# Sigmoid with its own sum, q and k rows padded by one element, and an earlier second gather in the state stage

### Which function is being tuned?

```python
# layer 0, on the group-normed x of shape (4, 192, 128, 128)
qkv = einsum('bchw,oc->bohw', x, qkv_w)
qkv = conv3x3_depthwise(qkv, qkv_dw_w)
q, k, v = split(qkv, 3, axis=1)                      # each 4 heads x 48 channels x 16384 pixels
q, k = q / norm(q), k / norm(k)
g = relu(einsum('bchw,oc->bohw', x, gate_w1) + gate_b1)
g = sigmoid(einsum('bchw,oc->bohw', g, gate_w2) + gate_b2)
dynamic_k = floor(48 * mean(g))                      # mean over all four images
attn = einsum('bhcn,bhdn->bhcd', q, k) * temperature # 48 x 48 for each head
# layer 1, on the group-normed x after layer 0: for each channel a scan over the pixels
k, v = x @ Wk.T, x @ Wv.T
no = maximum(o, u + k_t); A = exp(o - no); Bw = exp(u + k_t - no)
y_t = (A * p + Bw * v_t) / (A * q + Bw)              # once forward, once backward; p, q, o are the state
```

### Which lines change?

The sigmoid's activation writes its sum through its accumulator output, VectorE's pass and its semaphore go, and those who waited for the pass wait for the sigmoid. Tile `ot` gets rows of 129 elements of which 128 are used; ScalarE's copies write by rows. In the state stage GpSimd issues the gathers of the first two pairs ahead of its blanking, no longer waits for the next pair's gather to land before it makes the low parts of this one, and leaves half of the blanking of `drr` to VectorE. A schedule of the statistics is written with a new constant EARLY.

```diff
-    SEEN = AHEAD + NJ
+    EARLY = NX - NJ - AHEAD
+    def seen_after(n):
+        return min(n + 1 + AHEAD + NJ + min((n + 1) // 4, EARLY), N)
...
             def gate_logits(n):
                 pe.wait_ge(act_out, evacuated(max(k for k in of_step[n] if tasks[k][1] == "g"))[0])
-                wait(pe, sum_done, n // 2)
+                wait(pe, sig_done, n // 2)
...
-                nc.scalar.activation(pz[:, :], pz[:, :], ACT.Sigmoid, bias=b2[:, 0:1]).then_inc(sig_done, 1)
+                nc.scalar.activation(pz[:, :], pz[:, :], ACT.Sigmoid, bias=b2[:, 0:1],
+                                     accum_out=gs[:, n // 2:n // 2 + 1]).then_inc(sig_done, 1)
...
-            def gate_sum(n):
-                dve.wait_ge(sig_done, n // 2 + 1)
-                wait(dve, sum_done, n // 2)
-                nc.vector.tensor_scalar(pz[:, :], pz[:, :], 0.0, None, ALU.max, ALU.add,
-                                        accum_out=gs[:, n // 2:n // 2 + 1]).then_inc(sum_done, 1)
...
-                if n % NJ == NJ - 1 and n < OWN:
+                if n % NJ == NJ - 1 - EARLY and n < OWN:
                     scaled_weights(n // NJ + 1)
-                if n + SEEN < N:
-                    reduce(n + SEEN)
+                for k in range(seen_after(n - 1), seen_after(n)):
+                    reduce(k)
...
-                if n >= 3 and n % 2:
-                    gate_sum(n - 2)
...
-        ot = st.sb("ot", [128, NTR, CPG, W])
+        ot = st.sb("ot", [128, NTR, CPG, W + 1])
...
-            return ot[:, triple % NTR, part * GC:(part + 1) * GC, :]
+            return ot[:, triple % NTR, part * GC:(part + 1) * GC, 0:W]
...
-                    nc.scalar.activation(rows[:, PB * bank:PB * bank + PB, :].rearrange("p c w -> p (c w)"), po[k % NBANK][:, :],
+                    nc.scalar.activation(rows[:, PB * bank:PB * bank + PB, :], by_row(po[k % NBANK][:, :]),
                                          ACT.Copy).then_inc(copied, 1)
...
+    FAR = NCH // 2
...
-            gather_tiles(nc, xg[:, 0], rows, idx[:, 0], loaded[0])
+            for m in range(2):
+                gather_tiles(nc, xg[:, m], rows, idx[:, m], loaded[m])
             nc.gpsimd.memset(plain(decr[:, :]), 0.0).then_inc(blanked, 1)
-            nc.gpsimd.memset(plain(drr[:, :, :]), 0.0).then_inc(blanked, 1)
+            nc.gpsimd.memset(plain(drr[:, 0:FAR, :]), 0.0).then_inc(blanked, 1)
             for m in range(NP):
-                if m + 1 < NP:
-                    wait(pool, beside, 2 * m)
-                    wait(pool, low, 2 * m)
+                if 0 < m and m + 1 < NP:
+                    pool.wait_ge(beside, 2 * m)
+                    pool.wait_ge(low, 2 * m)
                     gather_tiles(nc, xg[:, (m + 1) % 2], rows, idx[:, m + 1], loaded[(m + 1) % 2])
-                    pool.wait_ge(loaded[(m + 1) % 2], 32 * ((m + 1) // 2 + 1))
                 pool.wait_ge(loaded[m % 2], 32 * (m // 2 + 1))
...
-            act.wait_ge(blanked, 2)
+            act.wait_ge(blanked, 3)
...
+            nc.vector.memset(plain(drr[:, FAR:NCH, :]), 0.0).then_inc(blanked, 1)
             nc.vector.memset(sums[:, :, :, :], 0.0).then_inc(cleared, 1)
...
-            dve.wait_ge(blanked, 1)
+            dve.wait_ge(blanked, 3)
```

More of the change, by code:

```diff
@@ L156, in normed_pointwise @@
         stored = [st.sem(f"stored{k}") for k in range(NU)]
-        high, low_p, low_v, product, act_out, dve_out, z_done, sig_done, sum_done = map(
-            st.sem, ("high", "low_p", "low_v", "product", "act_out", "dve_out", "z_done", "sig_done", "sum_done"))
+        high, low_p, low_v, product, act_out, dve_out, z_done, sig_done = map(
+            st.sem, ("high", "low_p", "low_v", "product", "act_out", "dve_out", "z_done", "sig_done"))
         reduced, stats, averaged, rooted, shifted, ready, main_ready, biased, blanked = map(
@@ L213, in _ @@
                     store(n, e)
-            sp.wait_ge(sum_done, N // 2)
+            sp.wait_ge(sig_done, N // 2)
             sp.dma_start(gate_sums.rearrange("a (q n) -> (a q) n", q=4), gs[0:128:32, :]).then_inc(gsum_stored, 16)
@@ L526, in _ @@
                         nc.vector.tensor_scalar(target(k), bank(k), column(k), None, ALU.add).then_inc(dve_out, 1)
-                if n >= 3 and n % 2:
-                    gate_sum(n - 2)
-                if n % NJ == NJ - 1 - AHEAD and n < OWN:
+                if n % NJ == NJ - 1 - AHEAD - EARLY and n < OWN:
                     channel_moments(n // NJ + 1)
-                if n % NJ == NJ - 2 and n < OWN:
+                if n % NJ == NJ - 2 - EARLY and n < OWN:
                     group_variance(n // NJ + 1)
-            gate_sum(N - 1)
 def depthwise_and_scores(nc, u, dww, turned_w, temperature, d, attn_d):
```

### Where does the old version spend its time?

How to read it: one execution, slowest core, us unless ns; L and a number is a source line. 1 busy time by engine, 2 the same in 40 slices (tenths; PEclk the granted TensorE clock), 3 DMA queues, 4 the chain that set the end, 5 groups by cost and what they waited for, 6 DMA issues and landing times. The chain is left out here.

```text
span 1973.7 us, 24739 instructions; the slowest of 8 cores (1947.3 to 1973.7 us)
## 1 busy us (share of the span) xinstructions
PE 1454.8 (74%) x9196; PEld 1035.2 (52%) x9196; DVE 1527.7 (77%) x1647; ACT 882.3 (45%) x1813; POOL 416.8 (21%) x306
## 2 busy tenths in 40 slices
PE   0789999999499999989467766876584566226666
PEld 0455567777399999989434342222463454212222
DVE  5888856554399999999599964667685999778882
ACT  1576754544167566562355430000321566645552
POOL 1466622121000000000233300000543554410000
PEclk9998989999799999999588886987796878657888
DMA  9555525554777768584899969996413332253431
GB/s 294 170 181 202 180 87 176 181 181 174 195 195 208 188 177 215 138 233 128 185 225 250 257 161 214 292 308 212 116 66 116 122 125 106 96 192 112 144 128 64
DMA packets 254097, 345.10 MB, mean 175 GB/s; under 512 B 16788, under 2 KB 181849, under 8 KB 253845
## 3 DMA queue, kind: packets, MB, share of 16 engines
q1 hardware_dynamic: 153465, 245.38, 41.9%
q10 hardware_dynamic: 88320, 55.59, 10.1%
q0 software_dynamic: 12192, 42.54, 7.8%
HBM read 216.96 MB, written 126.49 MB: 174 GB/s over the span
## 5 line engine op out<-in xcount | busy, mean ns | idle before, releaser
L735 PE MATMUL dw_p<-dw_it,dw_tt 128*128 128x128 f32 x2688 | 312.0, 280 | 42.1 <-DVE dw_tt L634 23.7
L735 PEld LDWEIGHTS dw_p<-dw_it,dw_tt 128*128 128x128 f32 x2688 | 309.8, 196 | 44.6 <-issue 24.6
L228 POOL TENSOR_TENSOR np_xs<-np_xt,np_xs 128x1024 fp32r<-128x1024 f32 x64 | 171.3, 2680 | 297.6 <-ACT np_xs L350 169.8
L634 DVE TENSOR_TENSOR dw_tt<-dw_mask,dw_tw 128x6192 f32<-128x6192 f32 x28 | 217.6, 7775 | 20.0 <-DMA dw_tw<-in_turned_w 15.4
L849 DVE SCALAR_TENSOR_TENSOR dw_vo<-dw_vi,dw_wv,dw_vo 128x1024 f32<-128x1024 f32 x128 | 183.4, 1441 | 3.2
L1017 PE MATMUL bc_p<-bc_z,bc_wc 128*32 128x256 f32 x2304 | 141.6, 412 | 59.8 <-DVE bc_z L1076 50.0
L1076 DVE STREAM_TRANSPOSE bc_z<-bc_xp 128x1536 f32<-128x1536 f32 x56 | 157.7, 2904 | 11.1 <-DMA bc_xp<-d 11.0
L917 POOL DMA_DIRECT2D bc_xp<-d x80 | 43.6, 553 | 564.1 <-POOLq L51 432.9
L1212 PE MATMUL ap_p<-ap_vt,ap_pw 96*96 96x512 f32 x256 | 137.8, 702 | 32.7 <-DMA ap_xt<-in_x 32.6
L1017 PEld LDWEIGHTS bc_p<-bc_z,bc_wc 128*32 128x32 f32 x2304 | 81.5, 118 | 120.0 <-DVE bc_z L1076 52.9
L400 DVE BATCH_NORM_STATS2 np_bn<-np_xt 128x6 f32<-128x512 f32 x192 | 119.9, 679 | 21.9 <-DMA np_xt<-in_x_tiles 21.9
(11 more groups left out here) (402 smaller groups left out, 3210.3 us busy)
## 6 DMA issues: line engine op xcount, KB each, us to landing
np_xt<-in_x_tiles SPq DMA_DIRECT2D x64, 768.0 KB, 4.5
u<-np_ut SPq DMA_DIRECT2D x32, 1024.0 KB, 4.3
d<-dw_ot ACTq DMA_DIRECT2D x28, 1024.0 KB, 9.0
dw_it<-u SPq DMA_DIRECT2D x54, 512.0 KB, 7.4
bc_xp<-d SPq DMA_DIRECT2D x100, 144.0 KB, 7.0
bc_xp<-d POOLq DMA_DIRECT2D x48, 288.0 KB, 7.8
t<-bc_xt ACTq DMA_DIRECT2D x16, 768.0 KB, 7.7
ap_vt<-d SPq DMA_DIRECT2D x16, 768.0 KB, 20.4
```

The source lines that it names most:

```text
L228: nc.gpsimd.tensor_tensor(xs[:, n % NS, 1, 0:3:2, :], tile_of(n)[:, 0:3:2, :], plain(xs[:, n % NS, 0, 0:3:2, :]), ALU.subtract).then_inc(l ...
L634: nc.vector.tensor_tensor(tt[:, n % NT, :, :].rearrange("p m (y i) -> p m y i", i=3), mask[:, :].rearrange("p (a y i) -> p a y i", a=1, i= ...
L735: last = mm(po[k % NBANK][:, c * W:(c + 1) * W], tt[:, n % NT, 3 * at + dx, 0:H], it[:, n % 2, at, dx:dx + W], start=dx == 0, stop=dx == 2 ...
```

### How fast was the old version?

| | before |
|---|---|
| time, median of 3 runs | 1978.13 us (1978.07 to 2013.3) |
| profiled execution, its own time | 1975.45 us |
| its span on the slowest core | 1973.7 us |
| TensorE busy | 1454.8 us (74%) |
| VectorE busy | 1527.7 us (77%) |
| ScalarE busy | 882.3 us (45%) |
| GpSimd busy | 416.8 us (21%) |
| mean granted TensorE clock, core 0 | 0.866 of full speed |

### What did the forecast say?

Three barrier-closed stages were taken as bounded by TensorE (gate, depthwise) and mostly VectorE (state); 16 + 22 + 4 = 42 us off 1978, say 40, gave 1938 us, range 1914 to 1962.

### Did it help?

New time over old: 0.9658, so faster.

| | before | changed |
|---|---|---|
| time, median of 4 runs | 1995.72 us (1978.07 to 2056.98) | 1911.39 us (1908.80 to 2002.66) |
| the runs that the ratio compares | 1978.07, 1978.13 | 1908.80, 1910.26, 1912.53 |
| ratio | | 0.9658, 95% interval 0.9630 to 0.9686 |
| span of the profiled execution | 1973.7 us | 1908.5 us |
| TensorE busy | 1454.8 us | 1412.4 us |

The ratio leaves out executions in which the cores of one die ran at a lower clock; 1978 us is therefore the number to set beside 1910. The change takes about 68 us off, 3.4%, where 40 us were forecast; 1910 lies just under the range's lower end of 1914.

The account below looks back on a forecast made before the run.

Parts of the forecast that it names:

- Gate stage, forecast 16 us: Gate stage: TensorE's 14.5 us of waits for VectorE's pass over the sigmoid's output go, plus a little clock: 16 us.
- a little clock: Gate stage: added to the 14.5 us of waits to reach 16 us, as products ran slower after a long wait.
- ScalarE had room: Gate stage: ScalarE has room, when TensorE waits for it instead of VectorE; no size of its own.
- Depthwise stage, forecast 22 us: Depthwise stage: padding takes each of four heads' score products from 20 to 14 us, 24 us, less some for loads: 22.
- floor of 42 ns: Depthwise score products: by columns alone 48/128 of 113 ns, or 42 ns an instruction; the estimate used was 55.
- The 2 us that were taken off for loads: Depthwise stage: loads that then show take a little off the 24 us, leaving 22.
- VectorE would have less to do than TensorE: Depthwise stage: VectorE, freed by some 40 us, has less to do than TensorE and doesn't limit the stage.
- State stage, forecast 4 us: State stage: about 1 us won at the start, later pairs held by VectorE's 9.6 us in 10.3; at most 5, counted 4.
- the early gather: State stage start: TensorE waited 6.49 us for first low parts, but weights were split only at 1402.4: about 1 us.
- The strongest way to the other side: Depthwise stage: each scattered element costs, not the stride; padding brings nothing, its store holds loads longer; total 1960 us.

### Why the prediction had the direction right and the size too small

The forecast was 1938 us, measured were 1910: 40 us were expected, about 68 came (ratio 0.9658, 0.9630 to 0.9686). The main cause is the padding of the q and k rows from 512 to 516 bytes: alone it took the kernel to 0.9817 of its time and its stage from 437.0 to 402.3 us, because TensorE's reads of 48 elements 512 bytes apart had been slow and had slowed VectorE and ScalarE beside them. The sigmoid's sum alone gave 0.9887, and the rest is the state stage. Every stage ends with a barrier and gained by itself, so the three add up: 20.1, 32.5 and 10.6 us.

*Gate stage, forecast 16 us.* The step was: TensorE's 14.5 us of waits for VectorE's pass over the sigmoid's output end, and a little clock, 1.5 us, comes back. Measured 20.1 us, and with this edit alone 18.4. The wait was rightly named, since it is gone from the trace, but both terms were mis-sized. In the stretch in which only gate products run, TensorE's idle time fell by 11.8 us and not by 14.5 (18.2 to 6.4 us), because its waits for the next image's statistics grew from 2.3 to 4.8 us. Its busy time for practically the same products fell by 7.9 us where 1.5 had been counted (169.3 to 161.4 us, granted clock 0.93 and 0.96). The forecast also left out VectorE's load. With the pass still made but awaited by nobody, the stage took 499.7 us: TensorE's busy time was as low (161.6 us), but its waits for statistics in the stretch were 9.9 us. So about two thirds of the gain come from the wait, clock included, and 5 to 6.5 us from VectorE being free earlier for the next image's statistics. VectorE was busy for 157 of 187.5 us there, so what was queued behind the pass came later, also where no one waited for the pass itself. That ScalarE had room for the accumulator reads (0.19 us, 32 times) held.

*Depthwise stage, forecast 22 us.* The step was: TensorE sets the end, the 512-byte stride is what makes the score products of one of the four heads take 20 us, and with it gone they take 14. Measured 12.2 us a head in the mean, 47.5 ns an instruction, against a floor of 42 ns that the forecast had worked out from columns and then raised to 55 on a guess. Four heads at 19.5 us in the mean before (77.9 / 4) and 12.2 after (48.6 / 4) are 29 us, nearly all of the stage's 30 us on the slowest core. TensorE's clock was at 1.00 during the products in both kernels, so it is no rival here. The 2 us that were taken off for loads that would then show did not come: the waits for loads were 18.4 us before and 18.1 after. So the mechanism was right, and the term of the sum was too small by a third (22 of 32.5 us). That VectorE would have less to do than TensorE there and not limit the end held as well: in the changed kernel it waits 27.1 us for ScalarE's root of the norms, which it hardly did before.

*State stage, forecast 4 us.* This step failed. It took VectorE's 9.6 us of busy time in the 10.3 us period of a pair of pixel chunks as work that would stay, and so allowed at most 5 us. Measured 10.6 us. Part of that busy time was no work: a 64-row subtraction that ran while GpSimd made its low parts took 1.67 us, where it takes 0.69 undisturbed. These collisions were the smaller part, though: with the wait put back into the changed kernel they were 2 us in all, and the stage lost 9.7. The pace was set by GpSimd's own chain: issue two gathers (2.2 us), stand idle for them to land (4.4 us), make two low parts (3.0 us), and only then issue the next. With the wait out, a turn took 8.2 us, all of it work of VectorE, which had no idle time between pairs any more, and the stage fell from 103.9 to 93.3 us. The wait alone does it: with only the wait taken out of the old kernel the stage took 94.2 us, with it put back into the changed one 103.0. The forecast looked at the early gather and put it at about 1 us, and no more than that is left to it, too little to tell from nothing; the later `wait_ge` that the diff deletes was priced through a bound that did not hold. TensorE's wait for GpSimd's low parts was read as a matter of the stage's start (6.49 us), while the trace of the kernel before has it again and again (16.6 us in six waits).

On the collision, the Trainium skill, page "SBUF — State Buffer", section "Who interferes with whom", says that a VectorE instruction with two SBUF inputs contends with a GpSimd instruction that reads SBUF; the 1.67 us beside 0.69 agree.

*The strongest way to the other side* was that each scattered element costs, whatever the stride, so that padding brings nothing. At 516 bytes and at 544 bytes a head takes 12 us, at 512 it took 20, with the same number of scattered elements: it did not hold. Nor did the store of the padded rows slow the loads: TensorE waited 18.1 us for them after 18.4.

The Trainium skill, page "SBUF — State Buffer", section "Specifications (TRN2)", gives 16-byte cache lines that want two hits each for full bandwidth. By that alone 512, 516 and 544 bytes would cost the same, as no two elements share a line at any of them; the traces have 20 us against 12, so what counts here is the distance in the memory and not the line.

*The sum.* 16 + 22 + 4 was rounded down to 40; the stages gave 20 + 32 + 11, 63 us in their medians, and 65 us lie between the two profiled spans. No other stage brought anything: those that the diff does not touch moved by under 2 us, and the schedule constant EARLY, which is 0 here, left the order of the statistics as it was.

### What carries over to other kernels?

Where TensorE reads columns out of a tile whose rows are 512 bytes long, pad the rows by an element or a few (129 and 136 elements instead of 128 were measured): the reads took 38% less time here (77.9 us in all before, 48.6 after), and the instructions of VectorE and ScalarE that ran beside them got their speed back. In a trace this shows as one instruction of a group that takes three to six times the usual. In a loop that gathers ahead, look at what an engine waits for and what its next instruction reads: a wait for data of the next turn ahead of work on this one puts the whole transfer into every turn (10.35 us a turn here, and 8.22 without the wait). Before taking an engine's busy time for a bound, compare the longest and the usual duration of each of its instructions; the excess may be no work, and then it can go away with its cause.

### What did the runs show of the hardware?

- Reads by TensorE of 48 float32 elements 512 bytes apart took 76 ns an instruction (77.9 us for 1024; both operands of the product are read by columns), and slowed instructions of two other engines while they ran: a VectorE product of two tiles from 6.60 to 20.36 us, a ScalarE copy of 128x512 from 0.60 to 3.87 us. At 516 or 544 bytes the same reads took 47 to 48 ns and the others 6.60 and 0.60 us. The Trainium skill, page "SBUF — State Buffer", section "SBUF: two separate sides", says that within the engine side "only the shared port pair causes contention" and that TensorE's and ScalarE's ports never wait on anyone; this trace disagrees, as VectorE and ScalarE slowed beside TensorE while GpSimd had no work at all. Which part of the memory the reads share was not measured, nor which of the two operands is the slow one.
- TensorE's busy time for practically the same 760 instructions of the gate stretch fell from 169.3 to 161.4 us when the waits in between went, with the granted clock of the stretch at 0.96 instead of 0.93. In the kernel before, seven products after a wait of 2.06 us came every 0.43 us at a granted clock of 0.50, the lower of the two levels (1.2 GHz), before they returned to one every 0.23 us at 1.00, the level that they had ahead of the wait. That wait of TensorE thus cost more than its length. The rows are the stretches ahead of the wait, after it, and from the return on (start:end, length, TensorE busy, weight loads, VectorE, ScalarE and GpSimd busy with their instructions, granted clock, DMA share, GB/s):

```profile
204.70:214.90 10.20, 9.48 (x45) 5.76 (x43) 9.83 (x12) 9.15 (x12) 8.05 (x4) 1.00 0.62 213
218.27:221.37 3.10, 3.10 (x11) 2.08 (x9) 2.00 (x4) 2.25 (x3) 0.85 (x1) 0.50 0.84 268
221.65:226.00 4.35, 4.35 (x25) 2.57 (x23) 3.10 (x7) 3.31 (x5) 2.86 (x2) 1.00 0.30 110
```
